# Splitting an expert tile's product over two half steps, and moving its scatters, in a fused Mamba and mixture-of-experts kernel

## The diff under test

The product of a tile is split: its first half stays at half step 3, its second goes to 4. The last matrix product goes from 4 to 5, its copy from 5 to 6 and the scatters from 6 and 7 to 8 and 9. The transpose of the rows goes from -1 to -2, their copy from 0 to -1, and the row numbers from 1 to -1; loads follow. The biases leave the weight tile: a ring of four small buffers of their own holds them, with a load of their own. The row numbers get six buffers in place of four. On TensorE, the last product now stands behind the up projection in the same half step.

```diff
-        iy = [sb(f"iy{i}", [P, NST], u32) for i in range(4)]
+        iy = [sb(f"iy{i}", [P, NST], u32) for i in range(6)]
+        eb = [sb(f"eb{i}", [P, 2 * NF]) for i in range(4)]
...
-            if c < 0 or r not in (9, 10, 11) or (q - FIRST) % PERIOD != 2:
+            if c < 0 or r not in (9, 10, 11) or (q - FIRST) % PERIOD != 1:
...
-            s = FIRST + PERIOD * i + 6
+            s = FIRST + PERIOD * i + 8
...
-                at_least(sp, s_ma, i - 1)
-                sp.dma_start(wp[i % 2][:, 0:W2], weights[:, 0:W2]).then_inc(s_mw[i % 2], 16)
+                at_least(sp, s_mf2, i - 1)
+                sp.dma_start(wp[i % 2][:, 0:B1], weights[:, 0:B1]).then_inc(s_mw[i % 2], 16)
+                at_least(sp, s_ma, i - 3)
+                sp.dma_start(eb[i % 4][:, :], weights[:, B1:W2]).then_inc(s_mw[i % 2], 16)
...
-                elif tile_at(s, -1) is not None:
-                    load_fc2(tile_at(s, -1), weights)
-                if tile_at(s, 2) is not None and tile_at(s, 2) + 2 < SLOT_TILES:
-                    load_rows(tile_at(s, 2) + 2)
+                elif tile_at(s, 0) is not None:
+                    load_fc2(tile_at(s, 0), weights)
+                if tile_at(s, 0) is not None and tile_at(s, 0) + 2 < SLOT_TILES:
+                    load_rows(tile_at(s, 0) + 2)
...
-                at_least(pe, s_my, i - 1)
+                at_least(pe, s_my, i - 2)
...
-                pe.wait_ge(s_mTc, min(i + 2, SLOT_TILES))
+                at_least(pe, s_my, i)
+                pe.wait_ge(s_mTc, min(i + 3, SLOT_TILES))
...
-                if tile_at(s, 4) is not None:
-                    expert_out(tile_at(s, 4))
+                if tile_at(s, -2) is not None:
+                    turn_rows(tile_at(s, -2))
                 if tile_at(s, 2) is not None:
                     expert_up(tile_at(s, 2))
-                if tile_at(s, -1) is not None:
-                    turn_rows(tile_at(s, -1))
+                if tile_at(s, 5) is not None:
+                    expert_out(tile_at(s, 5))
...
-                if tile_at(s, 0) is not None:
-                    copy_rowsT(tile_at(s, 0))
-                    take_row_weights(tile_at(s, 0))
+                if tile_at(s, -1) is not None:
+                    copy_rowsT(tile_at(s, -1))
+                    take_row_weights(tile_at(s, -1))
...
-                if tile_at(s, 5) is not None:
-                    copy_out(tile_at(s, 5))
+                if tile_at(s, 6) is not None:
+                    copy_out(tile_at(s, 6))
...
-            def expert_product(i):
-                dv.wait_ge(s_mf2, i + 1)
-                dv.wait_ge(s_mg, i + 1)
-                for f in range(NF):
-                    a = eact[i % 2][:, f, :]
-                    m = dv.scalar_tensor_tensor(out=a, in0=fh[2][:, f * ST:(f + 1) * ST],
-                                                scalar=wp[i % 2][:, B1 + f:B1 + f + 1], in1=a, op0=ALU.add,
-                                                op1=ALU.mult)
-                m.then_inc(s_ma, 1)
+            def expert_product(i, f):
+
+                if f == 0:
+                    dv.wait_ge(s_mf2, i + 1)
+                    dv.wait_ge(s_mg, i + 1)
+                a = eact[i % 2][:, f, :]
+                m = dv.scalar_tensor_tensor(out=a, in0=fh[2][:, f * ST:(f + 1) * ST], scalar=eb[i % 4][:, f:f + 1],
+                                            in1=a, op0=ALU.add, op1=ALU.mult)
+                if f == NF - 1:
+                    m.then_inc(s_ma, 1)
...
-                    expert_product(tile_at(q, 3))
+                    expert_product(tile_at(q, 3), 0)
+                elif tile_at(q, 4) is not None:
+                    expert_product(tile_at(q, 4), 1)
...
-                if tile_at(q, 1) is not None:
-                    output_rows(tile_at(q, 1))
+                if tile_at(q, -1) is not None:
+                    output_rows(tile_at(q, -1))
```

More of the change, by code:

```diff
@@ L660, in expert_gate @@
                 pe.wait_ge(s_mTc, i + 1)
-                pe.wait_ge(s_mw[i % 2], (i // 2 + 1) * 16)
+                pe.wait_ge(s_mw[i % 2], (i // 2 + 1) * 32)
                 pe.wait_ge(s_a, ND * NC)
@@ L784, in _ @@
             state_sum(NQ - 1)
-            for s in range(NQ, FIRST + PERIOD * (SLOT_TILES - 1) + 5):
-                if tile_at(s, 4) is not None:
-                    expert_out(tile_at(s, 4))
+            for s in range(NQ, FIRST + PERIOD * (SLOT_TILES - 1) + 6):
+                if tile_at(s, 5) is not None:
+                    expert_out(tile_at(s, 5))
             turn_back(NC - 1, 2)
@@ L916, in gelu @@
                     e = sa.activation(eact[i % 2][:, f, :], fh[1][:, f * ST:(f + 1) * ST], ACT.Gelu,
-                                      bias=wp[i % 2][:, B1 + NF + f:B1 + NF + f + 1])
+                                      bias=eb[i % 4][:, NF + f:NF + f + 1])
                 e.then_inc(s_mg, 1)
@@ L1063, in _ @@
                     softplus_log(c + 1, 1)
-            for s in range(NQ, FIRST + PERIOD * (SLOT_TILES - 1) + 6):
-                if tile_at(s, 5) is not None:
-                    copy_out(tile_at(s, 5))
+            for s in range(NQ, FIRST + PERIOD * (SLOT_TILES - 1) + 7):
+                if tile_at(s, 6) is not None:
+                    copy_out(tile_at(s, 6))
                 if tile_at(s, 2) is not None:
@@ L1126, in scatter @@
                     at_least(gp, s_pst, mamba_rows_added(scatter_step(i, 0)) * 16)
-                gp.indirect_dma_start(out_rows, bass.IndirectOffsetOnAxis(iy[i % 4][:, t:t + 1], 0),
+                gp.indirect_dma_start(out_rows, bass.IndirectOffsetOnAxis(iy[i % 6][:, t:t + 1], 0),
                                       ys[i % 2][:, t, :], None, bounds_check=B * L - 1, oob_is_err=False,
@@ L1249, in output_rows @@
                 dv.wait_ge(s_mx[i % 2], (i // 2 + 1) * 16)
-                at_least(dv, s_mys[i % 2], (i // 2 - 1) * NST * 16)
-                dv.tensor_copy(iy[i % 4][:, :], xs[i % 2][:, :, RN]).then_inc(s_iy, 1)
+                at_least(dv, s_mys[i % 2], (i // 2 - 2) * NST * 16)
+                dv.tensor_copy(iy[i % 6][:, :], xs[i % 2][:, :, RN]).then_inc(s_iy, 1)
             def shared_product(c, f):
@@ L1486, in _ @@
                         make_du(c + 1, 1)
-            for s in range(NQ, FIRST + PERIOD * (SLOT_TILES - 1) + 4):
-                if tile_at(s, 3) is not None:
-                    expert_product(tile_at(s, 3))
+            for s in range(NQ, FIRST + PERIOD * (SLOT_TILES - 1) + 5):
+                if tile_at(s, 4) is not None:
+                    expert_product(tile_at(s, 4), 1)
             gate(NC - 1, 2)
```

## What the kernel has to compute

```python
def block(x):
    xn = layernorm(x)
    # Mamba: d_in 512, 16 states per channel
    x_, res = split(xn @ W_in)
    u = silu(causal_conv4(x_) + conv_b)
    delta, Bm, Cm = split(u @ W_x)            # 64, 16, 16 columns
    delta = softplus(delta @ W_dt + b_dt)
    for t in range(L):
        state = exp(delta[t] * A) * state + delta[t] * Bm[t] * u[t]
        y[t] = (state * Cm[t]).sum(states)
    mamba = ((y + u * D) * silu(res)) @ W_out
    # experts: top 3 of softmax(xn @ gate_w.T), weights normalized
    for e in experts:
        xh, g = split(xn @ fc1_w[e].T + fc1_b[e])    # 256 and 256 columns
        ye = (gelu(g) * xh * geglu_mult[e]) @ fc2_w[e].T + fc2_b[e]
        moe += weight_of_expert[e] * ye
    return x + mamba + moe + shared_expert(xn)
```

## Where the time went without the edit

| what | value |
|---|---|
| time, median of 3 runs | 1354.05 us (1351.66 to 1355.78) |
| the profiled execution: its time, its span | 1353.33 us, 1351.4 us |
| VectorE (DVE) busy | 1272.7 us, 94% |
| TensorE (PE) busy | 1146.6 us, 85% |
| ScalarE (ACT) busy | 984.9 us, 73% |
| GpSimd (POOL) busy | 976.2 us, 72% |
| from 360 to 1325 us: DVE busy | 313.62 + 314.02 + 320.65 = 948.3 of 965 us |
| from 1325 us to the end: DVE busy | 4.14 of 26 us |

### Profiler output for the unedited kernel

One profiled execution on the slowest core, in us unless ns is written; L12 is line 12 of the kernel. 1 busy time (PEld: TensorE's weight loads), 2 busy tenths in 40 slices (PEclk: granted clock), 3 DMA queues, 4 the chain that ended last, 5 costly groups with the idle time before them and its releaser, 6 DMA issues. The chain is left out here.

```text
span 1351.4 us, 19799 instructions
## 1 busy us (share of the span) xinstructions
PE 1146.6 (85%) x5740; PEld 867.4 (64%) x5740; DVE 1272.7 (94%) x1665; ACT 984.9 (73%) x1810; POOL 976.2 (72%) x511
## 2 busy tenths in 40 slices
PE   2927999799997989799889979799888989797875
PEld 2604666466665767677767767677766767676764
DVE  7598999989989999999999999999999999999993
ACT  1426566455663898898898888898898898987871
POOL 0206888978977568787777867777778778787885
PEclk9758999899998999999899989999899989999999
DMA  9894546746555667677676677668676676767751
GB/s 334 304 410 177 183 161 210 250 166 192 175 192 174 208 183 228 193 228 208 194 236 190 213 204 221 193 207 214 201 238 189 203 201 210 225 197 213 218 187 16
DMA packets 124506, 281.91 MB, mean 209 GB/s; under 512 B 16928, under 2 KB 66224, under 8 KB 124272
## 3 DMA queue, kind: packets, MB, share of 16 engines
q1 hardware_dynamic: 94240, 231.63, 52.0%
q0 software_dynamic: 29296, 45.88, 14.6%
q10 hardware_dynamic: 864, 3.15, 0.6%
HBM read 222.69 MB, written 61.57 MB: 210 GB/s over the span
## 5 line engine op out<-in xcount | busy, mean ns | idle before, releaser
L1116 POOL TENSOR_TENSOR scanbuf<-scanbuf,spreadbuf 128x1024 f32<-128x1024 f32 x255 | 653.6, 2563 | 237.0 <-DVE y L1190 232.2
L1200 DVE TENSOR_TENSOR_SCAN scanbuf<-scanbuf,state,y 128x512 f32<-128x512 f32 x384 | 468.8, 1261 | 0.0
L890 ACT ACTIVATE scanbuf<-region,am 128x512 f32<-128x512 f32 x512 | 340.2, 715 | 108.0 <-DVE scanbuf L1200 62.9
L1190 DVE TENSOR_TENSOR y<-region,spreadbuf 128x512 f32<-128x512 f32 x512 | 364.4, 755 | 0.0
L699 PE MATMUL y<-ident,scanbuf 128*128 128x128 f32 x2048 | 281.7, 283 | 67.2 <-POOL scanbuf L1116 66.4
L699 PEld LDWEIGHTS y<-ident,scanbuf 128*128 128x128 f32 x2048 | 242.6, 146 | 118.7 <-POOL scanbuf L1116 93.0
L655 PE MATMUL fh<-moebuf,wp 128*128 128x256 f32 x992 | 252.0, 399 | 32.2 <-ACT moebuf L902 29.9
L1127 POOL DMA_INDIRECT out<-moebuf,iy x124 | 226.8, 1829 | 42.7 <-issue 12.8
L655 PEld LDWEIGHTS fh<-moebuf,wp 128*128 128x128 f32 x992 | 190.5, 199 | 82.8 <-ACT moebuf L902 40.7
L1200 DVE TENSOR_TENSOR_SCAN scanbuf<-scanbuf,y 128x512 f32<-128x512 f32 x128 | 148.5, 1201 | 0.3 <-ACT scanbuf L890 0.3
L1104 POOL DMA_INDIRECT slot_inputs<-moebuf,slot x96 | 114.2, 1190 | 21.2 <-issue 20.6
(11 more groups left out here) (143 smaller groups left out, 1422.7 us busy)
## 6 DMA issues: line engine op xcount, KB each, us to landing
spreadbuf<-bc_rows SPq DMA_DIRECT2D x256, 512.0 KB, 4.8
wp<-in_packs SPq DMA_DIRECT2D x62, 514.0 KB, 5.1
moebuf<-slot_inputs SPq DMA_DIRECT2D x62, 258.0 KB, 5.2
wp<-in_packs SPq DMA_DIRECT2D x62, 257.0 KB, 4.9
slot_inputs<-gatedbuf POOLq DMA_DIRECT2D x17, 903.0 KB, 22.0
region<-in_x SPq DMA_DIRECT2D x4, 1024.0 KB, 9.4
xn_rows<-region SPq DMA_DIRECT2D x8, 512.0 KB, 5.8
xa<-in_x SPq DMA_DIRECT2D x8, 512.0 KB, 6.4
```

What stands on the lines that cost most here:

```text
L890: e = sa.activation(dA[q % DAR][:, i, :], delta[:, d, :], ACT.Exp, scale=am[:, at:at + 1])
L1116: gp.tensor_tensor(hC[q % 3], h[q % 3], Cb[k % 2], ALU.mult).then_inc(s_hC, 1)
L1190: dv.tensor_tensor(dBu[i][:, :], du[:, d, :], Bb[k % 2][:, i, :], ALU.mult).then_inc(s_dBu, 1)
L1200: dv.tensor_tensor_scan(h[q % 3][:, i, :], dA[q % DAR][:, i, :], dBu[i][:, :], 0.0 if first else state[:, at:at + 1], ALU.mult, ALU.add).t ...
```

## Expected

VectorE was taken to bound the expert stage, busy 948.3 of 965 us. Products' idle time (-4 us), relief of GpSimd and drives (-6) and tail (+1) summed to -9 us, giving 1345 us, between 1335 and 1356.

## Timing with the edit

Slower: a run takes 3.6% more time than it did.

The changed kernel takes 1401.9 us (median of 6 runs, 1398.85 to 1406.14) where the kernel before took 1353.7 us in the same runs: a ratio of 1.036, with a 95% interval of 1.034 to 1.038. It was forecast at 1345 us.

A forecast was written before the change was run, and what follows sets the result against it.

The forecast's parts named there:

- The split was to relieve GpSimd: GpSimd's state product and scatter (4.4 us) outlast a bare VectorE half step; half a product more saves 0.15 us for 40 tiles, 6 us.
- The drives were to get shorter: VectorE's drives beside a late GpSimd state product: two take 1.52 or 1.43 us, undisturbed ones 1.29; part of the 6 us.
- The products' idle time: VectorE's products idle 7.8 us behind the up projection, which TensorE now reaches earlier; half is won, about 4 us.
- The way to a slower kernel that was named: Up projection and last product share a TensorE half step, state sums come late, scans wait: 0.2 us a tile, 12 us, 1366 us.
- The tail: At the kernel's end, the last scatter comes no earlier; a loss of about 1 us.
- The small load of the biases: One more small load per tile, on a queue that VectorE doesn't wait for; no time counted for it in the sum.

## Afterwards

### Why the prediction was wrong

The forecast was 1345 us, faster by 9 us; the kernel got slower by 48 us. The main cause is the split of the product. With half a product in each of two half steps, VectorE's next instructions often start just as GpSimd begins a scatter; the scatters get longer (1832 to 2236 ns in the mean), GpSimd's state product behind them ends later, and VectorE's row numbers, step-size instructions and some drives are held until it has ended. With a third buffer for a tile's result in both, which takes away a wait of ScalarE for landing scatters, the changed kernel took 1397.0 us, and 1382.5 us once the products were put together again. VectorE's busy time fell with it from 1293.2 to 1267.9 us, below the 1272.7 us of the kernel before, so in sum the longer instructions go with the split. The second cause is the order on TensorE: alone, with the same third buffer, it took 1367.5 us, 13 us more than before the change, with VectorE idle for 102 us of the span (79 us before, 107 us in the changed kernel). Some 5 us more are a wait for landing scatters, and 15 us by the medians (9 us by the ratios) lie with the new half steps of the row numbers and the scatters, once the order is changed too. What the split costs by itself, on the kernel before, no run shows.

- **The split was to relieve GpSimd, for 6 us.** This step failed. It put GpSimd's state product and scatter at 4.4 us together, wherever they stand, and gave each VectorE half step beside a scatter half a product more, which makes 4.1 us. That is still too short for 4.4 us, but this can't be the reason alone: before the change most scatters lay beside half steps with no product at all. What the sum left out is that the scatter gets longer. In the changed kernel 38 of the 124 scatters began within 0.1 us behind the start of a drive or of another VectorE instruction with two operands in SBUF; these took 2.99 us in the mean, the others 1.86 us. Before the change one scatter began so, and with the products together again two, and the mean was 1.74 us. In the half step of the Gelu, GpSimd's state product ended 0.9 us after VectorE's scans (0.24 us before), and that half step grew from 4.39 to 5.06 us. The row numbers went from 330 to 682 ns.
- **The drives were to get shorter.** They did, from 752 to 728 ns. But only the instruction that waits had changed: the row numbers and two step-size instructions took over more than the drives gave back. With the row numbers alone put back in their old half step (1403.2 us, with the third buffer) the drives took it again (749 ns).
- **The products' idle time was to fall from 7.8 us by half.** It rose to 17.3 us, and VectorE's gates waited for TensorE for 14.2 us, where it had been 1.0 us. TensorE's half step ahead of the up projection did get emptier; but the last product behind it waits for ScalarE's copy of the next rows in that same half step (33 us), ScalarE's copy of the result then waits for the product (75 us, 16 us before), and what these two owe VectorE comes late.
- **The way to a slower kernel that was named** was this order on TensorE, at 1366 us. The order alone, with the third buffer, took 1367.5 us, but that its size came so near is luck, as its path was another: it was said to make the state sums late, to fill the ring of state buffers and so to hold up the scans. The sums did come late, but the scans never waited for it; VectorE's products and gates waited for TensorE.
- **The tail was put at 1 us more.** From the start of the last state product to the end of the last store it took 18.1 us before and 19.9 us after.
- **The small load of the biases was put at nothing.** It was not tried by itself; it is in the run of the order alone, so at most a part of those 13 us.
- **One wait was not seen at all.** From the scatter of a tile to the copy that takes its buffer again there were four half steps, and now three. It cost some 5 us here; at two half steps, with the scatters alone moved, it cost 57 us (1410.5 us), and with a third buffer that move cost nothing (1352.3 us).

### What to carry to other kernels

When work is balanced between half steps, compare the sums one half step at a time, and don't take the other engine's instruction at its old length: look in the trace at what will start beside it, as here two halves of a product cost more than both of them in one half step. When a stage is moved into the half step of another engine's stage that uses the same PSUM bank, expect a wait: TensorE's last product waited 33 us for ScalarE's copy of the rows, where with one half step between them it had waited for nothing. When a stage is moved, count for every ring how many half steps lie between the release of a buffer and its next use, and give an experiment that moves it alone the spare buffer that it needs, or it measures its own wait.

### What the runs showed of the hardware

- VectorE's drives (two operands in SBUF) and its copy of row numbers (SBUF to SBUF) were held until GpSimd's state product ended: two drives took 2.36 us in place of 1.29 us and ended 1.16 us after it, and a copy of two columns, 134 ns at its shortest, took up to 2834 ns. The expert product, which reads one operand from PSUM, kept its 460 ns (464 before). The Trainium skill states on its page "GPSIMD Engine Reference", section "8. Key points", that GpSimd shares its SBUF interfaces with VectorE, with contention for instructions "in a 2-port perf mode or with two SBUF inputs". The drives and the products agree with it.
- The scatter's time hangs on what VectorE does when it begins. In the changed kernel a scatter that began within 0.1 us behind the start of a drive took a median 2.70 us (17 of them), one that began over 0.3 us behind it 1.85 us (15), and one that began beside an expert product 1.59 us (7). Why, no run here shows.
- A scatter of 128 rows lands a median 6.0 us after its start. In the changed kernel the copy that takes its buffer again starts a median 2.3 us after the landing, so a room of three half steps by the program, 14.9 us by their mean lengths, is about 8.3 us in fact (an estimate, the sum of the two medians): GpSimd works behind, and ScalarE ahead of, the half step that the program names.
- After TensorE had waited 3.67 us for ScalarE, eight matmuls of the last product took 3.64 us, where eight undisturbed ones took 1.89 us. The granted clock was 0.54 in these 3.7 us, which is near the lower of its two levels (1.2 GHz), and 1.00 in the 5 us ahead, which hold the wait. Here the wait was paid for twice. The product after the wait and an undisturbed one, in the changed kernel:

```profile
708.85 1.89 PE L682 MATMUL fh<-wp,moebuf 128*128 128x256 f32 x8
...
722.17 3.64 PE L682 MATMUL fh<-wp,moebuf 128*128 128x256 f32 x8 [3.67 <-ACT moebuf L907]
```
